# Attention loop of a macaron layer on eight cores: values between the score halves, sums behind, and roundings at other steps

**Profile.** The page is one execution under the profiler, slowest core; times in us unless marked ns, Lnnn a source line. Parts: engine busy times, 40 slices in busy tenths (PEclk is TensorE's granted clock), DMA queues, the critical chain, the costliest instruction groups (busy, mean ns, idle before and its releaser), DMA issues.

```text
span 430.7 us, 5219 instructions; the slowest of 8 cores (427.8 to 430.7 us)
## 1 busy us (share of the span) xinstructions
PE 403.3 (94%) x2056; PEld 289.7 (67%) x2056; DVE 225.8 (52%) x343; ACT 163.8 (38%) x217; POOL 160.5 (37%) x122
## 2 busy tenths in 40 slices
PE   7999999999999899989688689998999999999997
PEld 5788788888887697543223223377887887888875
DVE  4613928728329846856433433153149188373395
ACT  1644451550551421233442544534534516404311
POOL 3475094580461410242222423121931926704011
PEclk9999999999999898999989889999999999999999
DMA  8956035151240000001011003000340443300002
GB/s 200 262 176 192 6 108 186 54 178 63 58 154 32 1 2 0 0 2 34 16 49 50 24 27 98 2 0 2 123 171 0 147 147 94 103 0 2 0 0 97
DMA packets 9240, 30.81 MB, mean 72 GB/s; under 512 B 1024, under 2 KB 1152, under 8 KB 9216
## 3 DMA queue, kind: packets, MB, share of 16 engines
q1 hardware_dynamic: 9216, 30.48, 22.7%
HBM read 29.43 MB, written 1.05 MB: 71 GB/s over the span
## 4 chain that ended last, share of the span: by engine, by line
PE 64%; DVE 21%; ACT 6%; DMA 3%; POOL 2%; issue 2%; SPq 0%; ACTq 0%; POOLq 0%
PE banks L813 30%; PE banks L821 11%; PE banks L959 7%; PE banks L912 5%; PE banks L936 5%; DMA stage<-weights 3%; DVE h L671 3%; PE banks L897 3%; ACT probs L594 2%; DVE first L642 2%; PE banks L858 2%; DVE mag L645 2%; POOL odd L440 1%; DVE top L643 1%; DVE keep L664 1%
## 5 line engine op out<-in xcount | busy, mean ns | idle before, releaser
L440 POOL TENSOR_TENSOR w<-stage,w 128x1024 fp32r<-128x1024 f32 x26 | 64.0, 2479 | 66.8 <-ACT w L507 66.8
L813 PE MATMUL banks<-xt_hi,w 128*128 128x512 f32 (+1 forms) x288 | 82.5, 368 | 0.8 <-POOL w L440 0.3
L813 PE MATMUL banks<-xt_hi,wb 128*128 128x512 f32 x256 | 80.0, 390 | 0.9 <-DVE h L684 0.9
L684 DVE TENSOR_TENSOR h<-h,banks 128x512 f32<-128x512 f32 x32 | 22.0, 687 | 97.5 <-ACT h L540 97.5
L540 ACT ACTIVATE h<-banks 128x512 f32<-128x512 f32 x32 | 19.2, 599 | 120.9 <-PE banks L813 120.9
L737 DVE TENSOR_REDUCE neg_max<-banks 128x2 f32<-128x1024 f32 x32 | 38.6, 1220 | 45.9 <-PE banks L912 45.9
L813 PEld LDWEIGHTS banks<-xt_hi,w 128*128 128x128 f32 x288 | 52.3, 188 | 11.1 <-issue 0.7
L813 PEld LDWEIGHTS banks<-xt_hi,wb 128*128 128x128 f32 x256 | 48.0, 188 | 11.6 <-DVE h L684 1.7
L813 PE MATMUL banks<-xt_lo,w 128*128 128x512 f32 (+1 forms) x144 | 52.7, 366 | 0.0
L813 PE MATMUL banks<-xt_lo,wb 128*128 128x512 f32 x128 | 49.8, 389 | 0.0
L594 ACT ACTIVATE probs<-banks 128x1024 f32<-128x1024 f32 x32 | 31.9, 1021 | 41.0 <-PE banks L943 40.9
(11 more groups left out here) (101 smaller groups left out, 512.8 us busy)
## 6 DMA issues: line engine op xcount, KB each, us to landing
stage<-weights SPq DMA_DIRECT2D x53, 512.0 KB, 4.7
residual<-tokens SPq DMA_DIRECT2D x4, 256.0 KB, 4.3
out<-residual SPq DMA_DIRECT2D x4, 256.0 KB, 2.1
cos<-cosines SPq DMA_DIRECT2D x1, 256.0 KB, 9.8
sin<-sines SPq DMA_DIRECT2D x1, 256.0 KB, 10.9
ident<-identity SPq DMA_DIRECT2D x1, 64.0 KB, 6.4
```

The source lines that it names most:

```text
L440: pool.tensor_tensor(piece_home(n, 1), stage[:, n % SLOTS, :], piece_home(n, 0).bitcast(FP32), ALU.subtract).then_inc(w_lo_by_pool, 1)
L684: dve.tensor_tensor(h[u % 2][:, r, :], h[u % 2][:, r, :], gu[:, r % 2, 1, :], ALU.mult).then_inc(h_done, 1)
L813: last = nc.tensor.matmul(gu[:, r % 2, kind, at], w[a][:, k, r, :], xt[b][:, k, at], start=k == 0 and n == 0, stop=k == KC - 1 and n == 2)
```

**Timings so far.**

| what | value |
|---|---|
| time, median of 3 | 434.36 us (432.37 to 480.56) |
| the profiled execution's own time | 432.53 us |
| its span on the slowest core | 430.7 us (cores: 427.8 to 430.7) |
| TensorE matmul busy, of the span | 403.3 us, 94% |
| VectorE, ScalarE, GpSimd busy | 225.8, 163.8, 160.5 us |
| 193.70 to 221.50 us: TensorE busy, granted clock | 23.45 of 27.80 us, 0.94 |
| 221.50 to 249.40 us: TensorE busy, granted clock | 22.42 of 27.90 us, 0.90 |
| 249.40 to 278.00 us: TensorE busy, granted clock | 26.56 of 28.60 us, 0.98 |
| TensorE idle before maxima matmuls (L912) until an exponential (L594) was done, 175 to 255 us | 9.0 us in 6 waits, longest 3.4 |
| TensorE idle before scores (L936) until the turned maxima were evicted (L585), 175 to 255 us | 2.4 us in 3 waits |

**Reference program.**

```python
x = x + 0.5 * ffn(layernorm(x))          # gated, 2:4 sparsified, 512 -> 2048 -> 512
x = x + attn(layernorm(x))
x = x + 0.5 * ffn(layernorm(x))

# attn: 16 heads of 32, 4 key/value heads, tiled over the queries' heads
Q = rope(x @ W_q)
K = rope(tile(x @ W_k))
V = tile(x @ W_v)
weights = softmax(einsum('bhqd,bhkd->bhqk', Q, K) / 32 ** 0.5)
out = einsum('bhqk,bhkd->bhqd', weights, V)
return out.reshape(b, s, d) @ W_o
```

**Patch.** In a step, the values now stand between the two halves of the scores, and the sums behind the second half. In the last step of a group the turning of the maxima stands ahead of the sums, the taking of the values follows the values, and the rounding of the outputs ("o_split") comes after the first step of the next group. Two of the five weight roundings move from a group's last step to the step before it. In the very last step, values come before sums. No operation is added or left out.

```diff
@@ -338,7 +338,7 @@
                       ("out", 3), ("add_out", 1), ("add_out", 2), ("norm_out", 1), ("add_out", 3), ("turn_out", 0),
                       ("turn_out", 1), ("norm_out", 2), ("norm_out", 3), ("turn_out", 2), ("turn_out", 3))
 
-        SPLIT_W_AT = {1: 0, 3: 1, 5: 2, 7: 3, 9: 4}
+        SPLIT_W_AT = {1: 0, 2: 1, 5: 2, 6: 3, 9: 4}
 
         def mixer_order():
             found = list(FIRST_STEPS)
@@ -366,17 +366,18 @@
                 g, kt = divmod(j, TILES)
                 wanted = last_scores(min(j + 1, UNITS - 1))
                 turns = kt == TILES - 1 and g < CHUNKS - 1
-                parts = ("sum", "value") if kt == TILES - 1 else ("value", "sum")
                 if turns:
                     add_maxima()
-                    found += [(parts[0], j), ("max_turn", g + 2)]
+                    found += [("max_turn", g + 2), ("sum", j)]
                 add_scores(wanted, True)
+                found.append(("value", j))
+                if turns:
+                    found.append(("normalise", g))
                 add_scores(wanted, not turns)
-                found.append((parts[turns], j))
                 if not turns:
-                    found.append((parts[1], j))
-                if kt == TILES - 1 and g < CHUNKS - 1:
-                    found += [("normalise", g), ("o_split", g)]
+                    found.append(("sum", j))
+                if kt == 0 and g > 0:
+                    found.append(("o_split", g - 1))
                 if j in SPLIT_W_AT:
                     found.append(("split_w", SPLIT_W_AT[j]))
                 if kt == TILES - 2 and g < CHUNKS - 1:
```

**Outcome.** Change in run time: -1.6%.

With the change the kernel takes 426.97 us (median of 9 runs, 426.09 to 458.81), before 434.17 us (median of 10 runs, 432.28 to 481.57). The ratio is 0.9843, with a 95% interval of 0.9805 to 0.9882: 7.2 us, or 1.6%, faster. The three times above 450 us (458.81 here, 480.56 and 481.57 before) belong to disturbed executions, which the ratio leaves out.

A forecast was written before the change was run, and what follows sets the result against it. TensorE was taken to bound the attention loop, idling mostly for an exponential on ScalarE. Gains of 15 us less 4 us of lost pairing gave about -11 us; 422.5 us was predicted, range 418 to 429.

The forecast's parts named there:

- The main cause: Start of second and third groups: moving both roundings out of ScalarE's queue ahead of the exponential removes 6.9 us of idle.
- the price of the new order: First and last groups: 32-row matmuls no longer paired where no maxima stand beside the scores, costing 3 to 4 us.
- The clock: Second and third groups: most of the lowered clock, 0.94 and 0.90 over 28 us each, about 4.5 us, goes.
- 6.9 us of idle time: Start of second and third groups: TensorE's two idle stretches of 3.45 us before its maxima go.
- 2 us in ordinary steps: Ordinary steps of second and third groups: values fill the 0.57 us wait, four times, about 2 us.
- 1 us of two turnings: Middle groups' share of the 1.5 us expected from turning the maxima ahead of the sums.
- The first group: Three steps of the first group: pairing lost with values between the score halves, some 0.3 us each.
- The last group: Last group's three steps and last turn: pairing lost without maxima beside the scores, about 1 us each.
- The turning of the maxima: Maxima turned ahead of the sums: hides most of the 0.69 us eviction waits, three times, 1.5 us.
- The sum: Whole kernel: gains of 15 us less losses of 4 us, about 11 us faster.
- The rival: Pairing lost in all 15 steps, 16 us; only 12 us idle back, clock low: 438 us; slower has 0.03.

**Why the prediction came out as it did.**

The forecast was 422.5 us, 12 us faster; the kernel took 426.97 us, 7.2 us faster than 434.17 us. The direction and the main cause were right; the price of the new order was set too low. So the outcome the forecast gave most weight, over 2% faster (0.68), did not come: 1.6% lies in its second, within 2% (0.29).

**The main cause: the rounding of the outputs, right.** In the kernel before, ScalarE's queue held at the start of the second and third groups an output rounding that first waited 1.67 us for GpSimd, then a weight rounding of 1.04 us, and only then the exponential for which TensorE sat idle for 3.45 us. The prediction named this pair as the largest term. Moving only the output rounding gave 422.68 us, a ratio of 0.9739 (0.9677 to 0.9801): all of the gain, and more than the full change. Moving only the two weight roundings gave 431.38 us (0.9954). Changing only the order of values and sums gave 433.97 us (0.9994, 0.9962 to 1.0025), nothing that can be told from the noise. The measured 1.6% is what the output rounding gives, 2.6%, less what the new order costs on balance.

**The clock, right.** About 4.5 us were expected from the clock, and in the middle groups the granted clock did go from 0.94 and 0.88 to 1.00. Together with the waits these groups became 13.8 us shorter, 56.2 us to 42.4 us; the terms of the prediction for them, 6.9 us of idle time, 4.5 us of clock, 2 us in ordinary steps and 1 us of two turnings, make 14.4 us. With only the output and weight roundings moved, a core at the full clock took 45.3 us for these groups, 10.9 us less than before. Its two long waits had become 6.0 us shorter in sum and the other waits there were unchanged, so by difference the clock was worth 4.9 us; the remaining 2.9 us are the new order's.

**The first group, wrong: the step that failed.** The prediction put the lost pairing in the first group at 0.3 us for each of three steps. It was 1.2 us: a step went from 4.00 to 5.20 us, and the group from 13.25 to 16.80 us. The prediction counted pairing (matmuls of 32 rows that run side by side) as lost only where no maxima stand beside the scores, and names no rows. In this group one set of maxima does stand beside the scores, but these maxima use the same 64 rows of the array as the scores, so they start only when the scores are through, 0.97 us later; the other set, which used to overlap with them, now stands alone between values and sums for 1.05 us. With the maxima of this group moved to the other rows the step measured 4.34 us, near the 4.3 us that the prediction's 0.3 us amounts to, though that kernel as a whole took 432.37 us, as its clock fell ahead of the group. The code of the kernel before shows the rows, in the order in which the maxima take their halves.

**The last group, right in size, partly by luck.** There are no maxima beside the halves there, and 1 us for each of three steps and for the last turn was expected, 4 us. It grew from 15.29 to 19.22 us, 3.9 us. With values behind both halves in the first and last groups only, the kernel took 419.69 us, 7.3 us less than the full change, and the last group 15.02 us: a step cost 1.41 us (4.57 instead of 3.16 us), not 1 us. The last turn cost 0.8 us (15.02 us against 14.24 us with only the roundings moved), so the order cost 5.0 us in all. What made it come out near 4 us is a gain of 1.1 us that the prediction did not count: with the output rounding alone moved, this group fell from 15.29 to 14.23 us. In the kernel before that rounding held up the exponentials here too, and one step's eight scores fell into two sets of four.

**The turning of the maxima, too high.** Hiding the 0.69 us wait for the eviction was to give 0.5 us, three times. The wait for the eviction is gone, but the first and the third turning now wait 0.64 and 0.95 us for VectorE's split of the maxima instead. Only the second turned without a wait. With the new order but both kinds of rounding left where they were, the first turning did not wait either, so its 0.64 us come from the moved weight rounding, not from the order.

**The sum, inexact.** The prediction's own losses, four times 1 us and three times 0.3 us, make 4.9 us, and it wrote 3 to 4. The -11 us that it gives as the sum lead from 434.36 to 423.4 us, not to 422.5 us. Its gains are 14.9 us; with 3.6 us instead of 0.9 us for the first group's steps its own terms come to 7.3 us. That this is so near the measured 7.2 us is partly luck, since the turning was too high as well.

**The rival, wrong.** The strongest way to a slower kernel was that pairing is lost in all 15 steps and the clock stays low. In the middle groups maxima stand beside each half, start 0.3 us after its scores and keep the pairing: a step fell from 5.48 to 4.72 us.

A word on the pairing itself. In this trace four 32-row score matmuls take 1.13 us and eight on all four row groups 1.15 us. The Trainium skill, "TensorEngine Tiling (Array Packing)", under Key Properties, says that such tiles work independently, and the trace agrees where the rows differ: scores and maxima start 0.01 us apart on different rows, 0.97 us apart on the same. The same place says that a change of tiling mode drains the engine. The trace agrees with a small cost for it: values that are followed by sums, in the same mode, took 0.89 us to the next start, and values that are followed by scores 1.00 us. So the extra switches of the new order cost, by an estimate from these starts, about 0.1 us each, and the lost pairing, not the switches, is the bulk of the loss.

**What to carry to other kernels.**

In an in-order queue, a small operation that waits for a third engine delays everything behind it. Look for the instruction ahead of the awaited one that waits itself, and put it where its input has long been there: that one move was worth 2.6% here. An order that fills a wait should be used only in the steps that have the wait; where matmuls of few rows already had partners to run beside, something put in between costs what the pairing had saved, 1.41 us a step in the last group here. And look up which rows two small matmuls use before counting on their running side by side.

**What the runs showed of the hardware that was not expected.**

**A clock that fell without a long wait.** With the maxima of the first group on the other rows of the array the granted clock of the slowest core was 0.51 for 13.92 us, while TensorE was busy for all of that time. Ahead of it, it had been busy for 11.28 of 12.48 us, with one wait of 1.14 us at the end. In the full change the same stage had 11.27 of 12.44 us busy and a wait of 0.99 us, and the clock stayed at 1.00. What differed in TensorE's order was that scores and maxima there ran one after the other rather than side by side. The clock fell on all eight cores of the one and on none of the other. Nor did the length of a wait decide it elsewhere: with only the output rounding moved, the same wait of 1.15 us stood in the second group on all eight cores, and the clock over that group was 0.93 on two and 1.00 on six. Why the clock fell in one case and not in the other stays open; it was not tried.

**A small cast that lasted until GpSimd was done.** VectorE rounds 128x16 maxima ahead of each turning. With GpSimd idle this took 0.18 us; with a weight rounding moved one step forward, GpSimd's low part runs beside it. VectorE, with values between the halves in the middle groups only:

```profile
202.44 2.25 DVE L754 CAST mag<-neg_max 128x16 fp32r<-128x16 f32 x1
```

GpSimd there:

```profile
202.32 2.34 POOL L447 TENSOR_TENSOR w<-stage,w 128x1024 fp32r<-128x1024 f32 x1 [1.64 <-ACT w L514]
```

The cast ends at 204.69, GpSimd at 204.66. TensorE's turning waited 1.83 us for it. In the full change the cast took 1.11 us and ended at 209.23, GpSimd at 209.19; with only the two weight roundings moved it took 2.27 us and ended at 206.37, GpSimd at 206.33. A reduction of 128x1024 that VectorE read from PSUM beside the GpSimd operation of the full change took 1.23 us, as long as with GpSimd idle, so not every VectorE instruction is held up. The Trainium skill, "GPSIMD Engine Reference", section 1 (Specifications), says that GpSimd's interfaces to SBUF are shared with VectorE, with contention for some forms of VectorE's instructions. These ends, 0.03 to 0.04 us apart, agree with that; that the interface is the cause was not isolated.
